# V projection of the next head pair moved into the attention loop of the second head

### What is the reference?

```python
def attn(x):                       # x: layernorm of the input
    Q = (x @ Wq.T + bq) * scale; K = (x @ Wk.T + bk) * scale; V = x @ Wv.T + bv
    scores = where(causal, Q @ K.T, -inf)          # per head, 128 wide
    return (softmax(scores) @ V) @ Wo.T + bo
x = x + attn(layernorm(x))
h = layernorm(x)
x = x + qlinear(silu(qlinear(h, wq_gate)) * qlinear(h, wq_up), wq_down)   # hidden 5632
```

### What does the change do?

V of pair p+1 is computed while the second head of pair p is in attention: after each of its eight blocks, behind the value matmuls, two V tiles, both in bank 6. VT becomes two tiles that alternate; the second lies in space that the layernorm has left. The load of the next V weights is issued at the start of the second head. Only the first pair keeps a V stage of its own; the last pair's second head has no V tiles.

```diff
@@ -380,7 +380,7 @@
 
         wvbuf = A6.ap()[:, 0:4096]
         wkbuf = A6.ap()[:, 4096:8192]
-        VT = A5.ap()[:, 0:4096]
+        VTbuf = [A5.ap()[:, 0:4096], a7b[:, 4096:8192]]
         kbuf = [A5.ap()[:, 4096:6144], A5.ap()[:, 6144:8192]]
         PTS4 = [PTS.ap()[:, 0:512], PTS.ap()[:, 512:1024],
                 H1T.ap()[:, 512:1024], H1T.ap()[:, 1536:2048]]
@@ -389,28 +389,33 @@
         wload(WT0.ap(), wo_in, 24576, 2048, "woC12")
         wload(WT1.ap(), wo_in, 26624, 2048, "woC13")
 
+        def emit_vmm(prv, kt, bkv):
+            vt = VTbuf[prv % 2]
+
+            def vmm(t, b=bkv, kt=kt):
+                last = None
+                for c in range(NCH):
+                    last = t.matmul(
+                        bankw(b, 256),
+                        h1F[:, c * 2048 + kt * 128:c * 2048 + (kt + 1) * 128],
+                        wvbuf[:, c * 256:(c + 1) * 256],
+                        start=(c == 0), stop=(c == NCH - 1))
+                return last
+            vrd = [wvbuf] + [h1F[:, c * 2048 + kt * 128:c * 2048 + (kt + 1) * 128]
+                             for c in range(NCH)]
+            OP("pe", vmm, reads=vrd, writes=[bank(bkv)],
+               label=f"v{prv}_{kt}")
+            dst = vt[:, kt * 256:(kt + 1) * 256]
+            OP("act", lambda a, b=bkv, d=dst: a.activation(d, bankw(b, 256),
+                                                           AF.Identity),
+               reads=[bank(bkv)], writes=[dst], label=f"ve{prv}_{kt}")
+
         for pr in range(8):
-            wload(wvbuf, wv_in, pr * 4096, 4096, f"wvL{pr}")
-            for kt in range(NT):
-                bkv = kt % 4
-
-                def vmm(t, b=bkv, kt=kt):
-                    last = None
-                    for c in range(NCH):
-                        last = t.matmul(
-                            bankw(b, 256),
-                            h1F[:, c * 2048 + kt * 128:c * 2048 + (kt + 1) * 128],
-                            wvbuf[:, c * 256:(c + 1) * 256],
-                            start=(c == 0), stop=(c == NCH - 1))
-                    return last
-                vrd = [wvbuf] + [h1F[:, c * 2048 + kt * 128:c * 2048 + (kt + 1) * 128]
-                                 for c in range(NCH)]
-                OP("pe", vmm, reads=vrd, writes=[bank(bkv)],
-                   label=f"v{pr}_{kt}")
-                dst = VT[:, kt * 256:(kt + 1) * 256]
-                OP("act", lambda a, b=bkv, d=dst: a.activation(d, bankw(b, 256),
-                                                               AF.Identity),
-                   reads=[bank(bkv)], writes=[dst], label=f"ve{pr}_{kt}")
+            VT = VTbuf[pr % 2]
+            if pr == 0:
+                wload(wvbuf, wv_in, 0, 4096, "wvL0")
+                for kt in range(NT):
+                    emit_vmm(0, kt, kt % 4)
             wload(wkbuf, wk_in, pr * 4096, 4096, f"wkL{pr}")
             if pr == 7:
                 wload(woA[:, 0:4096], wo_in, 0, 4096, "woA0")
@@ -447,6 +452,8 @@
                 elif pr == 7:
                     wload(woA[:, 4096:8192], wo_in, 4096, 4096, "woA1")
                     wload(A5.ap()[:, 4096:6144], wo_in, 28672, 2048, "woC14")
+                else:
+                    wload(wvbuf, wv_in, (pr + 1) * 4096, 4096, f"wvL{pr + 1}")
 
                 def s_group(idx, j):
                     R = RJ[j]
@@ -546,14 +553,15 @@
                     for rr in range(R):
                         pdst = pds[rr]
 
-                        def avm(t, rr=rr, R=R, pdst=pdst, hp=hp, avb=avb):
+                        def avm(t, rr=rr, R=R, pdst=pdst, hp=hp, avb=avb,
+                                vt=VT):
                             last = None
                             for sub in range(4):
                                 kk = rr * 4 + sub
                                 last = t.matmul(
                                     avb,
                                     pdst[:, sub * 128:(sub + 1) * 128],
-                                    VT[:, kk * 256 + hp * 128:kk * 256 + (hp + 1) * 128],
+                                    vt[:, kk * 256 + hp * 128:kk * 256 + (hp + 1) * 128],
                                     start=(kk == 0), stop=(kk == R * 4 - 1))
                             return last
                         OP("pe", avm, reads=[pdst, VT], writes=[avb],
@@ -596,6 +604,9 @@
                         kproj_kt(1, idx - 4)
                     if prev is not None:
                         ptav_av(*prev, pds)
+                    if hp == 1 and pr < 7:
+                        emit_vmm(pr + 1, 2 * idx, 6)
+                        emit_vmm(pr + 1, 2 * idx + 1, 6)
                     prev2, prev = prev, (idx, j)
                 evac_ae(*prev2)
                 pds = ptav_tr(*prev)
```

### What does the profiler show before the change?

One profiled execution on the slowest core, in us unless ns is written; L12 is line 12 of the kernel. 1 busy time (PEld: TensorE's weight loads), 2 busy tenths in 40 slices (PEclk: granted clock), 3 DMA queues, 4 the chain that ended last, 5 costly groups with the idle time before them and its releaser, 6 DMA issues.

```text
span 2555.8 us, 31071 instructions; the slowest of 8 cores (2534.9 to 2555.8 us)
## 1 busy us (share of the span) xinstructions
PE 2067.8 (81%) x11819; PEld 1146.2 (45%) x12000; DVE 781.5 (31%) x1508; ACT 705.3 (28%) x1556; POOL 96.3 (4%) x175
## 2 busy tenths in 40 slices
PE   1896757677676877767686787898999999989999
PEld 1444435454454546455454333443444444444444
DVE  4424230413224041322413323333233223323222
ACT  2333352534435253443525200211011001201110
POOL 0000000000000000000000000101011001001000
PEclk9996878778687877868787788999999999999999
DMA  7574011020200102020021100665075315614622
GB/s 205 145 157 116 1 17 25 1 42 1 42 1 2 41 1 42 1 42 1 15 44 25 50 33 33 116 116 107 1 128 103 58 34 106 125 26 83 119 55 116
DMA packets 29667, 151.75 MB, mean 59 GB/s; under 512 B 3392, under 2 KB 3472, under 8 KB 16976
## 3 DMA queue, kind: packets, MB, share of 16 engines
q0 software_dynamic: 23760, 107.79, 23.8%
q1 hardware_dynamic: 5760, 41.95, 4.7%
HBM read 248.82 MB, written 8.39 MB: 101 GB/s over the span
## 4 chain that ended last, share of the span: by engine, by line
PE 72%; ACT 9%; DVE 8%; issue 6%; DMA 5%; POOL 0%; DVEq 0%; ACTq 0%; POOLq 0%
PE PS L832 12%; PE PS L773 12%; PE PS L803 11%; PE PS L400 9%; PE PS L425 8%; ACT PSA L496 5%; PE PS L346 4%; PE PS L553 4%; PE PS L635 4%; DVE SM L475 4%; DMA A<-wvp 3%; PE PS L461 3%; DVE BNS L277 2%; PE PS L520 2%; PE PS L467 1%
## 5 line engine op out<-in xcount | busy, mean ns | idle before, releaser
L475 DVE TENSOR_REDUCE SM<-PS 128x1 f32<-128x512 f32 x320 | 205.6, 686 | 589.8 <-PE PS L461 531.5
L400 PE MATMUL PS<-A 128*128 128x256 bf16 x2048 | 238.9, 282 | 26.6 <-DMA A<-wvp 25.3
L832 PE MATMUL PS<-A 128*128 128x512 bf16 x1006 | 243.8, 383 | 17.5 <-DVE A L819 16.6
L425 PE MATMUL PS<-A 128*128 128x512 bf16 x992 | 227.5, 379 | 23.6 <-ACT A L436 22.3
L400 PEld LDWEIGHTS PS<-A 128*128 128x128 bf16 x2048 | 206.8, 101 | 58.1 <-issue 28.0
L553 PE MATMUL PS<-A,PTS 128*128 128x128 bf16 x640 | 80.0, 279 | 166.9 <-ACT A L580 74.6
L803 PE MATMUL PS<-A 128*128 128x512 bf16 x939 | 208.5, 379 | 1.1
L773 PE MATMUL PS<-A 128*128 128x512 bf16 x878 | 196.0, 380 | 3.8 <-DVE A L725 2.9
L784 ACT ACTIVATE A<-PS,SGP 128x512 f32<-128x512 f32 x88 | 60.5, 687 | 486.3 <-PE PS L773 469.4
L496 ACT ACTIVATE PSA<-PS,SM 128x512 bf16<-128x512 f32 x224 | 150.9, 684 | 95.8 <-DVE SM L484 95.1
L832 PEld LDWEIGHTS PS<-A 128*128 128x128 bf16 x1024 | 100.6, 99 | 140.6 <-issue 22.3
(11 more groups left out here) (107 smaller groups left out, 2204.3 us busy)
## 6 DMA issues: line engine op xcount, KB each, us to landing
A<-xown SPq DMA_DIRECT2D x16, 1024.0 KB, 5.9
A<-x SPq DMA_DIRECT2D x16, 1024.0 KB, 10.0
A<-wgp POOLq DMA_DIRECT2D x16, 1024.0 KB, 9.2
A<-wup POOLq DMA_DIRECT2D x16, 1024.0 KB, 10.6
A<-wdp POOLq DMA_DIRECT2D x32, 512.0 KB, 11.2
A<-wqp POOLq DMA_DIRECT2D x8, 1024.0 KB, 12.4
A<-wvp POOLq DMA_DIRECT2D x8, 1024.0 KB, 11.6
A<-wkp POOLq DMA_DIRECT2D x8, 1024.0 KB, 15.3
```

What stands on the lines that cost most here:

```text
L400: last = t.matmul(bankw(b, 256), h1F[:, c * 2048 + kt * 128:c * 2048 + (kt + 1) * 128], wvbuf[:, c * 256:(c + 1) * 256], start=(c == 0), s ...
L425: last = t.matmul(bank(6), wkbuf[:, c * 256 + hp * 128:c * 256 + (hp + 1) * 128], h1F[:, c * 2048 + kt * 512:c * 2048 + (kt + 1) * 512], s ...
L475: OP("dve", lambda v, rr=rr, base=base, r2=r2: v.reduce_max(sm(24 + 4 * r2 + rr), bank(base + rr), axis=AX.X), reads=[bank(base + rr)], wr ...
L832: last = t.matmul(bank(b), aF[:, k * 1024 + tt * 128:k * 1024 + (tt + 1) * 128], wd_tile(k)[:, dm * 512:(dm + 1) * 512], start=(k == 0), s ...
```

### How fast was the old version?

| what | before |
|---|---|
| median time | 2557.29 us |
| the profiled execution: time, span | 2557.32 us, 2555.8 us |
| TensorE matmul busy | 2067.8 us (81%) |
| VectorE, ScalarE busy | 781.5 us, 705.3 us |
| V matmuls (L400) busy | 238.9 us |
| from one V stage to the next (840.16 to 988.27) | 148.1 us |
| chain of waits, shares | PE 72%, ACT 9%, DVE 8%, issue 6%, DMA 5% |

### What did the forecast say?

It took the chain of waits, not any engine's work, to bound the second heads. Terms of +1.4, less 1.5 hidden, +3 for the clock made about +2.5 us a pair, times seven +18: 2575 us, range 2525 to 2635.

### What happened to the run time?

Change in run time: +0.87%.

The changed kernel took 1.0087 times as long as the kernel before (95% interval 1.0068 to 1.0107), about 22 us more; its median is 2583.21 us, and its profiled execution took 2581.06 us with a span of 2579.5 us.

What follows compares the result with a forecast made beforehand.

Steps and rivals of the forecast that it cites:

- the chain of waits: Second heads: scores, row maxima, exponentials, value matmuls, next scores; 16 V tiles behind the value matmuls lengthen it by 29.5 us.
- The V stage and its wait: Seven pairs: removing the stand-alone V stage, 29.5 us, and its weight wait, 3.6 us, saves 33.1 us a pair.
- The eviction of the shared bank: Both V tiles of a block use bank 6; the second waits 0.62 us for the first's eviction, 5.0 us a pair.
- The 1.5 us a pair: First block of the second head: part of its softmax is hidden in return, perhaps 1.5 us.
- The clock: Second heads: slower first V tiles against faster attention matmuls around them, together +3 us a pair.
- 9.6 were forecast: Slow-clock loss per pair: each block's first V tile runs partly at 1.2 GHz, 1.2 us longer.
- the 6.4 us a pair of the forecast: Clock gain per pair: the attention matmuls around each block's first V tile gain some 0.8 us.
- 1.4 less 1.5 plus 3 us a pair: Stage and wait removed, tiles and evictions added: +1.4; hidden softmax: 1.5; clock: +3; stated together as about +2.5.
- The way to end not slower: Second heads: V tiles raise the granted clock from 0.61 to nearly 1; about 2510 us; no chance of its own given.
- the full 9 us a pair: Second heads at nearly full clock: the 23.82 us of attention matmuls shrink by up to 9 us a pair.

### Why was the prediction right?

**The main cause: the moved V tiles stand on the chain of waits, behind the matmuls that wait, and so are paid nearly in full.** The prediction said that V, placed behind the value matmuls and ahead of the next block's scores, lengthens the chain instead of filling its pause. This was the step that carried it, and it held. In the changed kernel the pause before the value matmuls is 203.6 us over all pairs against 195.2 before. With both V tiles moved ahead of the value matmuls and nothing else changed the kernel took 2468 us instead of 2583; with the V tiles left out, 2364; with both tiles as one operation, evicted once, ahead of the value matmuls, 2363. The last two show that V costs next to nothing in that place, and that the change put it beside it. In the traces here TensorE takes its matmuls in program order: the value matmuls wait for the end of ScalarE's exponentials and of a copy behind them (118.5 us of the waits end with that copy), and what stands behind the value matmuls waits too.

**The V stage and its wait, 33.1 us a pair saved:** right in its main part. The V stage of seven pairs went, and weights that were waited for 25.3 us now cost 4.8. What the prediction left out is that the first K tile of a pair follows the sparse end of a head instead of 29 us of dense V. It takes 5.3 to 6.5 us, at a granted clock of 0.67 in one window, where the first pair's, behind its V stage, takes 3.6. The busy time of the K matmuls rose from 231.6 to 247.7 us, 16 us (both on core 1, where all 1024 are recorded).

**The eviction of the shared bank, forecast as 0.62 us a block and 5.0 us a pair:** measured 53.8 us in 56 waits, 7.7 us a pair. Seven of eight blocks did wait 0.62 us. The term was too small by the first block alone, which waits 3.54 us in six of the seven pairs: there the eviction of the first V tile stands behind four exponentials on ScalarE. The 1.5 us a pair that the prediction hid in that block's softmax were there: the waits before the transposes fell from 40.0 to 25.7 us, 2.0 a pair. The wait for the eviction is what it had not counted. With both tiles in the halves of the bank and one eviction, in the same place, the kernel took 2522 us, 61 less than 2583, and these waits were gone.

The Trainium skill says (Perfetto Trace Analysis, Matmuls) that independent groups of matmuls should rotate through different PSUM banks, so that the eviction of one overlaps the next. The traces agree: the V stage of the kernel before, over four banks, has no wait for an eviction of V, and tiles that share a bank have 53.8 us of them. But it was the smaller of two costs: the place was worth 115 us with the bank still shared. The Trainium skill also says (PSUM — Partial Sum Buffer, Engine vs sequencer instructions) that ScalarE's queue is strictly first in, first out; the 3.54 us agree.

**The clock, forecast as +3 us a pair:** too pessimistic by about that much. The loss was there: V matmuls took 291.4 us instead of 238.9, 7.5 us a pair where 9.6 were forecast. In each pair three to six of the eight first tiles of a block took 2.6 to 3.6 us (one such stretch was granted 0.50, the lower level of 1.2 GHz); a tile at 2.4 GHz takes 1.91, as most second tiles do. The gain was larger than the 6.4 us a pair of the forecast: transposes fell by 30 us, value matmuls by 19, scores and masks by 23 (mean times count), 72 us or 10 a pair. Against the V and K matmuls' 52.5 and 16 that is about zero.

Added up over the lines:

| part | us |
|---|---|
| V stage out, the same tiles in, at their old pace | 0 |
| waits for weights, 25.3 to 4.8 | -20.5 |
| waits for a V eviction | +53.8 |
| V matmuls slower | +52.5 |
| K matmuls slower | +16 |
| attention matmuls faster | -72 |
| waits before transposes, 40.0 to 25.7 | -14.3 |
| waits before value matmuls, with the smaller releasers (214.9 to 225.0) | +10.1 |
| sum | +25.6 |

The spans differ by 23.7 us. Busy times of neighbouring lines overlap and each trace is of one core, so nearer than this it does not close.

The forecast was +18 us, the measured difference about 22. That they lie so close is partly luck. The forecast's own terms, 1.4 less 1.5 plus 3 us a pair, make 2.9 a pair and 20 us, which it rounded to 2.5 and 18. Of these terms the evictions were too small by 19 us and the weights by 5, and it put nothing for the longer waits before the value matmuls, 10 us; the clock was too large by about 24, and what was hidden too small by 4. These errors nearly cancel. The mechanism does not rest on them: V standing on the chain is shown by the kernels with V moved and with V left out.

**The way to end not slower** was that V would lift the granted clock of the stretch from 0.61 to nearly 1, for about 2510 us (with the full 9 us a pair that it names, its terms give about 2493). The clock rose to 0.84 with V behind the value matmuls, where TensorE still idles for 29.4 of 85.70 us; with V in the pauses, and 8.5 of 52.98 us idle, it was 0.99. So that way was open, but through the order of the work.

That the copy behind the exponentials holds the value matmuls because both use one PSUM bank, which the program orders as a whole, is read from the program and the releasers (L588 in the changed kernel) and was not tried by itself.

### What carries over to other kernels?

A filler has to stand, in the program order of its engine, ahead of the instruction that waits, not behind it: look in the timeline at which instruction carries the idle time, and put the filler before that one. Then look at what splits the filler: two tiles in one bank, with an eviction queued behind the very work that is to be hidden, gave about half of the gain here (2468 us against 2363 with one operation and one eviction). Work that moves from a dense stage into a sparse one also changes its clock, and that of what follows.

### What had not been expected

The kernel with all of V in the pauses was as fast as the one with no V in the loop (2363 and 2364 us). Its waits for the K weights were longer (35.7 us, against 26.8 without V and 4.8 in the changed kernel), but its second heads ran at 0.99 of the clock against 0.67. In one second head of each, 29.25 us of V matmuls made the stretch no longer (52.98 us against 53.85): TensorE's idle time fell from 25.9 to 8.5 us, and its other matmuls, mostly attention's, from 27.9 to 15.3. So the pauses took up more than half of the filler, and the matmuls that it sped up paid for the rest. By the program the K weights start to load only when the second head's last scores are done, so a faster end of the head leaves more of their load in sight: this is the next wait of that kernel.
